# Transposed context in one whole-row transfer, and the second pair's query copied by ScalarE

## The chip, the cores and the metric

The kernel runs on the 8 cores of one Trainium2 chip. Each core takes the context of one of the two batch rows (four cores share a batch row) and a window of up to 128 tokens of it; nothing is exchanged between cores. The time is device microseconds of the slowest core, the median of several executions. A comparison of two kernels is a ratio of such times.

## The reference

One layer on `x` (2, 128, 256): cross attention to a context of 2048 rows of 128, then a state-space block, then a mixture of experts. The change lies in the first microseconds of the cross attention; cut to what matters:

```python
# xattn: 16 query heads, 8 key/value heads (a "pair" of query heads shares one)
q = (text_hidden @ Wq)                 # text_hidden = layernorm(x)
k = (vision_tokens @ Wk)               # vision_tokens = context, 2048 x 128
v = (vision_tokens @ Wv)
scores = einsum('bhtd,bhsd->bhts', q, k) / sqrt(128)
scores = where(mask, scores, -inf)
out = softmax(scores) @ v ... @ Wo
x = x + xattn(layernorm(x), ctx, mask)
x = x + ssm(layernorm(x)); x = x + moe(layernorm(x))
```

## The kernel before, in words

Every engine's program is written out by hand in issue order, and engines meet through semaphores only. Five streams matter: SyncE (SP), which issues nearly all DMAs; TensorE (PE); ScalarE (ACT); VectorE (DVE); GpSimd (POOL).

**Cross attention.** Keys are never formed. For a pair p the query of its two heads is projected (`project_q(p)`, L410, into PSUM tile `misc_ps`), copied to SBUF as `qT`, and folded with the key weights (`fold_k(p)`, L417, again into `misc_ps`): the product qk is scored directly against the transposed context. So that the product keeps its precision at a fast matmul rate, each operand is split into a rounded high part and a remainder: ACT casts the high part (`ctxT_hi`, L821; `qk_hi`, L816), DVE subtracts it (`ctxT_lo`, `qk_lo`, both L987). Pair 0 is special: its weights are folded beforehand (`fold_weights`, L399), so its product comes straight from `project_q(0)`.

There are 16 units n (one per query head), two for each pair. A unit has four score banks of 512 context columns (`bank_scores(n, j)`: three matmuls, L428, L429, L432). DVE scales and masks each bank with `pen`, a penalty row made from the mask (`mask_bank`, L996; the first half of `pen` is made on DVE at L1040, the second on ACT at L839), takes the row maximum (`unit_max`, L1001), and ACT takes one exponential over the unit's 2048 columns (`exponentials(n)`, L781). PE then transposes the probabilities (`turn_probs`, L442), ACT and DVE copy them as a high and a low part, and PE sums them against the context (L455, L461). The order of units is a fixed software pipeline: after the scores of unit 0 come `project_q(1)`, banks 0 and 1 of unit 1, `fold_k(1)`, banks 2 and 3 of unit 1, and only then `turn_probs(0, 0)`, which needs the first exponentials.

**The start.** SP issues, in this order: `x` (128 KB), the transposed context `ctx_t` in four column pieces of 512 columns (256 KB each, 2 KB of each row of 8 KB), the mask, broadcast to all partitions (256 KB), the weights of pair 1 (320 KB), the context (1 MB), and more weights. ACT's own queue issues the weights of pair 0. DVE normalises x, PE keeps itself busy with transposes of the identity (L498) and runs `fold_weights` and `project_q(0)`.

Of the kernel before, what the change touches and what calls it, by code (L numbers as in the profile page):

```python
# [16 lines left out]
P = 128  # L17
# [12 lines left out]
BANK = 512  # L30
NB = S // BANK
# [31 lines left out]
def cross_attention_ssm_moe(nc, x, live_row, ctx, ctx_t, mask, wqk, wvo, wv_t, win_t, small_by_row, small_by_head, wout_t, w1, w2, out):  # L63
    with ExitStack() as stack:
        def sem(name):
            return stack.enter_context(nc.semaphore(name))
# [10 lines left out]
        misc_ps = psum("misc_ps", [P, BANK])  # L77
# [129 lines left out]


        x_in, mask_in, vec_in = sem("x_in"), sem("mask_in"), sem("vec_in")
        ctxT_in = [sem(f"ctxT_in{j}") for j in range(NB)]  # L210
        ctx_in, wvo_in = sem("ctx_in"), sem("wvo_in")
        wqk_in = [sem(f"wqk_in{buf}") for buf in range(2)]
        win_in, wout_in, w1_in, w2_in, out_sent = sem("win_in"), sem("wout_in"), sem("w1_in"), sem("w2_in"), sem("out_sent")
# [50 lines left out]
        @block.sync  # L264
        def _(sp):
            sp.dma_start(x_sb[:], x).then_inc(x_in, 16)
            for j in range(NB):
                cols = slice(j * BANK, (j + 1) * BANK)
                sp.dma_start(ctxT_raw[:, cols], ctx_t[:, cols]).then_inc(ctxT_in[j], 16)
            sp.dma_start(mask_u8[:], mask.partition_broadcast(P)).then_inc(mask_in, 16)  # L270
            sp.dma_start(wqk_sb[:, 1], wqk[1]).then_inc(wqk_in[1], 16)
            sp.dma_start(ctx_raw[:], ctx.rearrange("(n p) v -> p n v", p=P)).then_inc(ctx_in, 16)
            sp.dma_start(wvo_sb[:], wvo[0]).then_inc(wvo_in, 16)
            sp.wait_ge(qk_ps, 1)
            sp.dma_start(wqk_sb[:, 0], wqk[2]).then_inc(wqk_in[0], 16)
            sp.dma_start(wv_last[:], wv_t).then_inc(wv_in, 16)
            sp.dma_start(by_row[:], small_by_row).then_inc(vec_in, 16)
            sp.dma_start(by_head[:].rearrange("p k h -> p (k h)"), small_by_head.partition_broadcast(P)).then_inc(vec_in, 16)
            sp.dma_start(live_cols[:], live_row.partition_broadcast(P)).then_inc(vec_in, 16)
            sp.dma_start(wout[:], wout_t.rearrange("(j p) n -> p j n", p=P)).then_inc(wout_in, 16)  # L280
            sp.dma_start(win[:], win_t.rearrange("(k p) n -> p k n", p=P)).then_inc(win_in, 16)
            sp.dma_start(w1_sb[:], w1.rearrange("(k p) g h -> p k g h", p=P)).then_inc(w1_in, 16)

            for i in range(1, NKV):
                if 2 <= i < LAST:
                    sp.wait_ge(qk_ps, i)
                    sp.dma_start(wqk_sb[:, (i + 1) % 2], wqk[i + 1]).then_inc(wqk_in[(i + 1) % 2], 16)
                sp.wait_ge(wvo_split, i)
                sp.dma_start(wvo_sb[:], wvo[i]).then_inc(wvo_in, 16)

            sp.wait_ge(pv, LAST)
            sp.dma_start(w2_sb[:], w2).then_inc(w2_in, 16)
            sp.wait_ge(res_ok, 1)
            sp.dma_start(out.rearrange("t (q c) -> q t c", q=PARTS), res[:]).then_inc(out_sent, 16)
            sp.wait_ge(out_sent, 16)
# [475 lines left out]
        def _(act):  # L771
            def high_probs(m, g):

                act.wait_ge(turned, 4 * m + g + 1)
                c = (m % 2) * P
                nc.scalar.copy(pt[(m // 2) % 2][:, 4 * g:4 * g + 4, c:c + P],  # L776
                               tr_ps[:, g % 2].rearrange("p (s t) -> p s t", s=4)).then_inc(turned_hi, 1)

            def exponentials(n):
                act.wait_ge(negmax, n + 1)  # L780
                nc.scalar.activation(probs[:, n % 2], probs[:, n % 2], ACT.Exp, bias=nmax[:, n % 2:n % 2 + 1], scale=1.0,  # L781
                                     accum_out=zsum[:, n:n + 1]).then_inc(exps, 1)
# [33 lines left out]
                nc.scalar.copy(qk_hi[:, p % 2], misc_ps[:, 0:2 * P]).then_inc(qkhi_ok, 1)  # L816

            def high_ctxT(j):
                act.wait_ge(ctxT_in[j], 16)
                js = slice(j * BANK, (j + 1) * BANK)  # L820
                nc.scalar.copy(ctxT_hi[:, js], ctxT_raw[:, js]).then_inc(ctxT_high, 1)  # L821

# [5 lines left out]
            nc.scalar.copy(folded(0), sc_ps[:, 0, 0:KT * P].rearrange("p (k d) -> p k d", k=KT)).then_inc(fold_ok[0], 1)  # L828
            act.wait_ge(xnT_ps, 1)
            nc.scalar.copy(xnT[:], tr_ps[:, 0, 0:KT * P].rearrange("p (k t) -> p k t", k=KT)).then_inc(xnT_ok, 1)  # L830
            for j in range(2):
                high_ctxT(j)
            high_qk(0)
# [7 lines left out]
            for n in range(NU):  # L841
                i, u = divmod(n, 2)
                if n == 2:
                    high_probs(0, 2)
                    high_probs(0, 3)
                    high_probs(1, 0)
                    take_q(2)
                    high_probs(1, 1)
                    high_probs(1, 2)
                    exponentials(n)  # L850
                    high_probs(1, 3)
                elif n == 3:
                    high_probs(2, 0)
                    high_probs(2, 1)
                    high_qk(2)
                    exponentials(n)
                    high_probs(2, 2)
                    high_probs(2, 3)
                elif u == 0:
                    if i >= 2:  # L860
                        high_outT(i - 2)
                    if n > 0:
                        high_probs(n - 1, 0)
                        high_probs(n - 1, 1)
                        high_probs(n - 1, 2)
                    if i >= 2:
                        high_v(i - 2)
                    if n > 0:
                        high_probs(n - 1, 3)
                    exponentials(n)  # L870
                    if 1 <= i < LAST:
                        take_q(i + 1)
                elif i == 0:
                    high_qk(1)
                    high_probs(0, 0)
                    high_probs(0, 1)
                    exponentials(n)
                else:
                    high_probs(n - 1, 0)
                    high_probs(n - 1, 1)  # L880
                    if i < LAST:
                        high_qk(i + 1)
                    high_probs(n - 1, 2)
                    high_probs(n - 1, 3)
                    exponentials(n)
                    if i == LAST:
                        high_outT(LAST - 1)
                    if i >= 2:
                        divide_y(i - 2)
# [84 lines left out]
        def _(dve):  # L974
# [66 lines left out]
            for n in range(NU):  # L1041
                i, u = divmod(n, 2)
                if u == 0 and i >= 3:
                    take_outT(i - 2)
                if n == 2:
                    low_probs(0, 0)
                    low_probs(0, 1)
                if n == 3:
                    low_probs(2, 0)
                    mask_bank(3, 3)  # L1050
                    unit_max(3)
                    low_probs(2, 1)
                    low_qk(2)
                    take_outT(0)
                    low_probs(2, 2)
                    low_probs(2, 3)
                    continue
                if n == 1:

                    dve.wait_ge(q_ps, 1)  # L1060
                    nc.vector.tensor_copy(qT[:], misc_ps[:, 0:2 * P]).then_inc(q_ok, 1)
                for j in range(NB):
                    if n == 1 and j == NB - 1:
                        low_qk(1)
                    mask_bank(n, j)
                    if j == NB - 1:
                        unit_max(n)
                    if n == 2 and j >= 2:
                        low_probs(0, j)
                    if n > 2 and u == 1:  # L1070
                        low_probs(n - 1, j)
                    if n > 2 and u == 0 and j == 1:
                        low_probs(n - 1, 0)
                        low_probs(n - 1, 1)
                    if n > 2 and u == 0 and j == 3:
                        low_probs(n - 1, 2)
                        if i >= 2:
                            low_v(i - 2)
                        low_probs(n - 1, 3)
                    if u == 1 and j == 1 and 1 <= i < LAST:  # L1080
                        low_qk(i + 1)
                if n == 2:
                    low_probs(1, 0)
                    mask_bank(3, 0)
                    low_probs(1, 1)
                    mask_bank(3, 1)
                    low_probs(1, 2)
                    mask_bank(3, 2)
                    low_probs(1, 3)
                if u == 0 and i >= 1:  # L1090
                    recip(2 * (i - 1), 2)
# [213 lines left out]
```

## Time and profile before

| | us |
|---|---|
| median of 3 runs (184.23 to 184.45) | 184.4 |
| the profiled execution | 184.75 |
| its span on the slowest core, core 6 | 183.0 |
| spans of the 8 cores | 178.7 to 183.0 |
| busy on core 6: PE, DVE, ACT, POOL | 171.9, 118.0, 102.0, 52.0 |

The span runs from the first to the last instruction of a core; the profiled execution took 1.75 us more than the longest span. PE is busy for 94% of the span of core 6.

### The profile page before, as it was taken

To read this page: it belongs to the slowest core of one execution; us is meant where nothing else is said; L and a number is where in the kernel's file an instruction comes from. 1 tells how busy PE (TensorE), PEld (TensorE's weight loads), DVE (VectorE), ACT (ScalarE), POOL (GpSimd) and SP (SyncE) were. 2 spreads that over 40 slices of the span, in tenths; PEclk is the share of its full clock that TensorE was granted. 3 is DMA by queue.
4 is the path that set the end of the run, shared out by engine and by line. 5 is a ranking of instruction groups with operands and counts; after the bars stand their busy time and mean duration, and the time that the engine had idled before them with its cause. 6 is when DMAs were issued, how large, how long until landed. Compare 5 with 4: busy or idle time off the path is not lost.

```text
span 183.0 us, 3158 instructions; the slowest of 8 cores (178.7 to 183.0 us)
## 1 busy us (share of the span) xinstructions
PE 171.9 (94%) x1171; PEld 147.8 (81%) x1171; DVE 118.0 (64%) x386; ACT 102.0 (56%) x179; POOL 52.0 (28%) x68
## 2 busy tenths in 40 slices
PE   5939999999999999999999999999999999998872
PEld 5928888878888888898889888888889898985540
DVE  1348897669396848757694878496776545853541
ACT  2253668374658556584756485657648530764540
POOL 2100999225003700640082019004601331042000
PEclk9996999999999999999999999999999999999999
DMA  4998489941200030021004000200110980000000
GB/s 127 179 257 264 83 303 360 333 196 51 96 0 2 11 136 0 2 89 58 0 0 147 0 0 2 72 0 4 25 48 16 333 338 5 4 0 0 4 0 7
DMA packets 5635, 16.25 MB, mean 89 GB/s; under 512 B 756, under 2 KB 1780, under 8 KB 5236
## 3 DMA queue, kind: packets, MB, share of 16 engines
q1 hardware_dynamic: 5476, 15.72, 27.5%
q10 hardware_dynamic: 144, 0.33, 0.5%
q8 instruction: 9, 0.15, 0.3%
q14 instruction: 6, 0.05, 0.1%
HBM read 16.02 MB, written 0.03 MB: 88 GB/s over the span
## 4 chain that ended last, share of the span: by engine, by line
PE 85%; DMA 5%; DVE 4%; issue 2%; ACT 1%; POOL 1%; SPq 0%; POOLq 0%; DVEq 0%
PE tr_ps L442 15%; PE pv_ps L455 14%; PE sc_ps L432 8%; PE sc_ps L428 8%; PE sc_ps L429 8%; PE pv_ps L461 7%; DMA ctxT_raw<-in_ctx_t 5%; PE misc_ps L410 4%; PE sc_ps L455 2%; PE misc_ps L417 2%; PE sc_ps L657 2%; PE sc_ps L762 2%; PE misc_ps L391 1%; PE misc_ps L392 1%; PE misc_ps L393 1%
## 5 line engine op out<-in xcount | busy, mean ns | idle before, releaser
L776 ACT CAST pt<-tr_ps 128x512 fp32r<-128x512 f32 x64 | 36.7, 588 | 45.9 <-PE tr_ps L442 45.8
L1007 DVE TENSOR_TENSOR pt<-tr_ps,pt 128x512 fp32r<-128x512 f32 x64 | 43.3, 687 | 16.8 <-ACT pt L776 16.7
L996 DVE CUSTOM_DVE_ANT_0 probs<-sc_ps,pen 128x512 f32<-128x512 f32 x64 | 43.2, 686 | 16.6 <-issue 16.4
L455 PE MATMUL pv_ps<-pt,ctx_hi 128*128 128x512 f32 x112 | 44.0, 418 | 0.0
L442 PE MATMUL tr_ps<-ident,probs 128*128 128x128 f32 x256 | 37.4, 273 | 0.1
L442 PEld LDWEIGHTS tr_ps<-ident,probs 128*128 128x128 f32 x256 | 30.6, 140 | 6.1 <-issue 1.0
L781 ACT ACTIVATE probs<-probs,nmax 128x2048 f32<-128x2048 f32 x16 | 32.2, 2010 | 3.7 <-DVE nmax L1001 3.2
L428 PE MATMUL sc_ps<-ctxT_hi,qk_hi 128*128 128x512 f32 x64 | 29.0, 452 | 2.7 <-ACT qk_hi L816 2.7
L461 PE MATMUL pv_ps<-pt,ctx_lo 128*128 128x256 f32 x112 | 31.4, 280 | 0.0
L328 POOL TENSOR_TENSOR outT_lo<-outT,outT_hi 128x256 fp32r<-128x256 f32 x7 | 5.1, 729 | 78.7 <-ACT outT_hi L789 78.7
L432 PE MATMUL sc_ps<-ctxT_hi,qk_lo 128*128 128x512 f32 x64 | 25.8, 404 | 0.1
L429 PE MATMUL sc_ps<-ctxT_lo,qk_hi 128*128 128x512 f32 x64 | 25.6, 400 | 0.0
L455 PEld LDWEIGHTS pv_ps<-pt,ctx_hi 128*128 128x128 f32 x112 | 21.1, 188 | 3.9 <-issue 0.3
L461 PEld LDWEIGHTS pv_ps<-pt,ctx_lo 128*128 128x128 f32 x112 | 21.2, 190 | 0.5
L428 PEld LDWEIGHTS sc_ps<-ctxT_hi,qk_hi 128*128 128x128 f32 x64 | 12.2, 191 | 4.3 <-ACT qk_hi L816 2.9
L432 PEld LDWEIGHTS sc_ps<-ctxT_hi,qk_lo 128*128 128x128 f32 x64 | 12.3, 192 | 3.3 <-DVE qk_lo L987 0.5
L429 PEld LDWEIGHTS sc_ps<-ctxT_lo,qk_hi 128*128 128x128 f32 x64 | 12.4, 194 | 1.0
L335 POOL TENSOR_TENSOR yacc<-yacc,y_new 128x256 f32<-128x256 f32 x14 | 10.3, 739 | 6.0 <-ACT y_new L805 5.5
L324 POOL TENSOR_TENSOR wvo_lo<-wvo_sb,wvo_hi 128x640 fp32r<-128x640 f32 x7 | 11.0, 1567 | 0.6
L498 PE MATMUL tr_ps<-ident 128*128 128x128 f32 x52 | 8.7, 325 | 1.9 <-POOL ident L307 1.9
L498 PEld LDWEIGHTS tr_ps<-ident 128*128 128x128 f32 x52 | 7.6, 171 | 2.0 <-POOL ident L307 1.9
L410 PEld LDWEIGHTS misc_ps<-xnT,wqk_sb 128*128 128x128 f32 x64 | 8.6, 202 | 0.7 <-ACT xnT L830 0.2
(210 smaller groups left out, 228.1 us busy)
## 6 DMA issues: line engine op xcount, KB each, us to landing
w_sb<-in_w SPq DMA_DIRECT2D x1, 3072.0 KB, 12.8
w_sb<-in_w SPq DMA_DIRECT2D x1, 2992.0 KB, 21.5
wvo_sb<-in_wvo SPq DMA_DIRECT2D x8, 320.0 KB, 3.0
wqk_sb<-in_wqk SPq DMA_DIRECT2D x7, 320.0 KB, 4.4
win<-in_win_t SPq DMA_DIRECT2D x1, 1288.0 KB, 13.7
ctxT_raw<-in_ctx_t SPq DMA_DIRECT2D x4, 256.0 KB, 9.5
wout<-in_wout_t SPq DMA_DIRECT2D x1, 512.0 KB, 10.8
wqk_sb<-in_wqk ACTq DMA_DIRECT2D x1, 320.0 KB, 3.1
```

The source lines that it names most:

```text
L410: last = nc.tensor.matmul(misc_ps[:, h * P:(h + 1) * P], wqk_sb[:, p % 2, k * 2 * P + h * P:k * 2 * P + (h + 1) * P], xnT[:, k], start=(k ...
L428: nc.tensor.matmul(sc_ps[:, j], qk_hi[:, buf, cols], ctxT_hi[:, js], start=True, stop=False)
L429: nc.tensor.matmul(sc_ps[:, j], qk_hi[:, buf, cols], ctxT_lo[:, js], start=False, stop=False)
L432: nc.tensor.matmul(sc_ps[:, j], qk_lo[:, buf, cols], ctxT_hi[:, js], start=False, stop=True).then_inc(scores, 1)
L442: last = nc.tensor.transpose(tr_ps[:, g % 2, s * P:(s + 1) * P], probs[:, m % 2, t * P:(t + 1) * P], ident[:])
L455: nc.tensor.matmul(pv_bank(s).rearrange("p (z h t) -> p z h t", z=2, h=2)[:, :, heads], ctx_hi[:, t], pt[s % 2][:, t].rearrange("p (z h t) ...
L461: last = nc.tensor.matmul(pv_bank(s)[:, 0:2 * P], ctx_lo[:, t], pt[s % 2][:, t, 0:2 * P], start=False, stop=(t == ST - 1))
L498: nc.tensor.transpose(bank[:, 0:P], ident[:], ident[:])
L776: nc.scalar.copy(pt[(m // 2) % 2][:, 4 * g:4 * g + 4, c:c + P], tr_ps[:, g % 2].rearrange("p (s t) -> p s t", s=4)).then_inc(turned_hi, 1)
L781: nc.scalar.activation(probs[:, n % 2], probs[:, n % 2], ACT.Exp, bias=nmax[:, n % 2:n % 2 + 1], scale=1.0, accum_out=zsum[:, n:n + 1]).th ...
L996: nc.vector.tensor_tensor_reduce(probs[:, n % 2, js], sc_ps[:, j], pen[:, js], SCALE, -3e38, ALU.add, ALU.max, mx[:, n % 2, j:j + 1]).then ...
L1007: nc.vector.tensor_tensor(buf[:, t4, 2 * P + c:3 * P + c], tr_ps[:, g % 2].rearrange("p (s t) -> p s t", s=4), buf[:, t4, c:c + P].bitcast ...
```

## The change

`ctx_t` comes in one DMA of whole rows with one semaphore instead of four DMAs with a semaphore each. ACT waits for that semaphore once, before the first of its four casts. And the query of pair 1, which DVE copied from PSUM ahead of the mask work of unit 1, is now copied by ACT, ahead of the exponentials of unit 0, with the helper `take_q` that serves the other pairs.

```diff
-        ctxT_in = [sem(f"ctxT_in{j}") for j in range(NB)]
+        ctxT_in = sem("ctxT_in")
...
-            for j in range(NB):
-                cols = slice(j * BANK, (j + 1) * BANK)
-                sp.dma_start(ctxT_raw[:, cols], ctx_t[:, cols]).then_inc(ctxT_in[j], 16)
+            sp.dma_start(ctxT_raw[:], ctx_t).then_inc(ctxT_in, 16)
...
             def high_ctxT(j):
-                act.wait_ge(ctxT_in[j], 16)
...
+            act.wait_ge(ctxT_in, 16)
             for j in range(2):
                 high_ctxT(j)
             high_qk(0)
...
+                    if n == 0:
+                        take_q(1)
                     exponentials(n)
...
-                if n == 1:
-
-                    dve.wait_ge(q_ps, 1)
-                    nc.vector.tensor_copy(qT[:], misc_ps[:, 0:2 * P]).then_inc(q_ok, 1)
```

SP's program at its start, before. `x_sb` is x, `ctxT_raw` the transposed context, `mask_u8` the mask:

```order
L266 DMA x_sb<-in_x 128x256
L269 DMA ctxT_raw<-in_ctx_t 128x512 x4
L270 DMA mask_u<-in_mask 128x2048
L271 DMA wqk_sb<-in_wqk 128x640
L272 DMA ctx_raw<-in_ctx 128x16x128
```

And SP's program there now:

```order
L266 DMA x_sb<-in_x 128x256
L267 DMA ctxT_raw<-in_ctx_t 128x2048
L268 DMA mask_u<-in_mask 128x2048
L269 DMA wqk_sb<-in_wqk 128x640
L270 DMA ctx_raw<-in_ctx 128x16x128
```

Four issues became one; what follows is in the same order.

ACT's program from the first copy to the casts of the first probabilities, before:

```order
L830 COPY xnT<-tr_ps 128x256
L821 CAST ctxT_hi<-ctxT_raw 128x512 x2
L816 CAST qk_hi<-misc_ps 128x256
L821 CAST ctxT_hi<-ctxT_raw 128x512 x2
L839 ACTIVATE pen<-mask_u,masked_bias 128x1024
L781 ACTIVATE probs,zsum<-probs,nmax 128x2048
L816 CAST qk_hi<-misc_ps 128x256
L776 CAST pt<-tr_ps 128x4x128 x2
```

And now, with the changed kernel's line numbers:

```order
L827 COPY xnT<-tr_ps 128x256
L818 CAST ctxT_hi<-ctxT_raw 128x512 x2
L814 CAST qk_hi<-misc_ps 128x256
L818 CAST ctxT_hi<-ctxT_raw 128x512 x2
L837 ACTIVATE pen<-mask_u,masked_bias 128x1024
L810 COPY qT<-misc_ps 128x256
L779 ACTIVATE probs,zsum<-probs,nmax 128x2048
L814 CAST qk_hi<-misc_ps 128x256
L774 CAST pt<-tr_ps 128x4x128 x2
```

The copy of `qT` stands between the penalty row and the first exponentials.

DVE's program from the end of unit 0 into unit 1, before:

```order
L1001 TENSOR_REDUCE nmax<-mx 128x1
L1061 COPY qT<-misc_ps 128x256
L994 MEMSET taker 128x1
L996 ISA probs,mx<-sc_ps,pen 128x512
L996 ISA mx 128x1
```

And now, with the same line numbers up to there, less the copy:

```order
L1001 TENSOR_REDUCE nmax<-mx 128x1
L994 MEMSET taker 128x1
L996 ISA probs,mx<-sc_ps,pen 128x512
L996 ISA mx 128x1
L994 MEMSET taker 128x1
```

The mask work of unit 1 follows the maximum of unit 0 directly. The orders of PE and POOL hold the same rows as before.

## Rows read from the trace of the kernel before

**Rows 1.** The page's first line.
```profile
span 183.0 us, 3158 instructions; the slowest of 8 cores (178.7 to 183.0 us)
```

**Rows 2.** Span and granted TensorE clock, four of the eight cores.
```profile
core 0: 181.2 us, clock 0.999
...
core 4: 178.7 us, clock 1.000
...
core 6: 183.0 us, clock 0.991
core 7: 179.9 us, clock 1.000
```

**Rows 3.** Timeline of core 6: start, length, engine, line [idle before <-releaser].
```profile
3.75 0.43 DVE L977 BATCH_NORM_STATS2 stats<-x_sb 128x6 f32<-128x256 f32 x1 [3.75 <-DMA x_sb<-in_x]
...
11.08 0.62 ACT L821 CAST ctxT_hi<-ctxT_raw 128x512 fp32r<-128x512 f32 x1 [2.94 <-DMA ctxT_raw<-in_ctx_t]
11.61 0.36 ACT L816 CAST qk_hi<-misc_ps 128x256 fp32r<-128x256 f32 x1
11.73 0.69 DVE L987 TENSOR_TENSOR ctxT_lo<-ctxT_raw,ctxT_hi 128x512 fp32r<-128x512 f32 x1 [2.87 <-ACT ctxT_hi L821]
...
12.02 0.50 PE L428 MATMUL sc_ps<-ctxT_hi,qk_hi 128*128 128x512 f32 x1 [2.71 <-ACT qk_hi L816]
...
12.34 0.42 DVE L987 TENSOR_TENSOR qk_lo<-misc_ps,qk_hi 128x256 fp32r<-128x256 f32 x1
...
13.22 1.15 ACT L839 ACTIVATE pen<-mask_u,masked_bias 128x1024 bf16<-128x1024 uint8 x1 [0.21 <-DMA mask_u<-in_mask]
...
13.88 0.69 DVE L1040 TENSOR_SCALAR pen<-mask_u 128x1024 bf16<-128x1024 uint8 x1
...
16.39 1.47 PE L410 MATMUL misc_ps<-xnT,wqk_sb 128*128 128x128 f32 x8
...
17.56 2.01 ACT L781 ACTIVATE probs<-probs,nmax 128x2048 f32<-128x2048 f32 x1 [3.19 <-DVE nmax L1001]
```

**Rows 4.** Timeline of core 4, the fastest, from the penalty row on.
```profile
10.97 0.69 DVE L1040 TENSOR_SCALAR pen<-mask_u 128x1024 bf16<-128x1024 uint8 x1
...
14.37 0.41 DVE L1061 COPY qT<-misc_ps 128x256 f32<-128x256 f32 x1
...
14.48 2.01 ACT L781 ACTIVATE probs<-probs,nmax 128x2048 f32<-128x2048 f32 x1 [2.40 <-DVE nmax L1001]
...
14.84 0.70 PE L417 MATMUL misc_ps<-qT,wqk_sb 128*128 128x256 f32 x2 [0.25 <-DVE qT L1061]
...
16.49 0.35 ACT L816 CAST qk_hi<-misc_ps 128x256 fp32r<-128x256 f32 x1
...
16.76 1.04 PE L442 MATMUL tr_ps<-ident,probs 128*128 128x128 f32 x8
```

**Rows 5.** The first exponentials on core 0 and on core 7.
```profile
16.86 2.01 ACT L781 ACTIVATE probs<-probs,nmax 128x2048 f32<-128x2048 f32 x1 [2.37 <-DVE nmax L1001]
15.53 2.01 ACT L781 ACTIVATE probs<-probs,nmax 128x2048 f32<-128x2048 f32 x1 [2.37 <-DVE nmax L1001]
```

**Rows 6.** The tile ctxT_raw on core 6: its four issues, and their time to landing.
```profile
L269 SPq DMA_DIRECT2D ctxT_raw<-in_ctx_t x4: 408/432/432, 1.2 to 2.6; - x4
...
DMA to landing us min/median/max: 5.5/9.5/9.7
```

**Rows 7.** Core 6 by stretches: engines' busy time, granted clock, DMA share, GB/s.
```profile
4.00:9.00 5.00, 4.98 (x31) 4.79 (x30) 2.04 (x6) 1.26 (x3) 0.82 (x2) 1.00 0.93 171
12.00:14.00 2.00, 1.92 (x7) 1.31 (x8) 2.00 (x5) 1.79 (x3) 0.00 (x0) 0.96 1.01 326
14.00:16.00 2.00, 2.00 (x7) 1.51 (x6) 1.96 (x9) 0.37 (x1) 0.00 (x0) 0.50 0.73 216
```

**Rows 8.** Waits of core 4 up to 16 us: total, times, longest.
```profile
DVE stats L977 <- DMA x_sb<-in_x: 4.7, 1, 4.7
...
PE misc_ps L417 <- DVE qT L1061: 0.3, 1, 0.3
```

## The prediction

> **What bounds the kernel now.** I read the page first, then the spans of all cores, then the start of the slowest and of the fastest core in order of time, and last the landings and DMA rates of that start.
>
> The span of the slowest core is 183.0 us [rows 1], but the cores, which do the same work, lie between 178.7 and 183.0 [rows 2]. So something that differs from core to core costs up to 4.3 us. The reader can find it by subtracting the start of the first exponentials from the span: core 4, 178.7 - 14.48 = 164.2; core 7, 179.9 - 15.53 = 164.4; core 0, 181.2 - 16.86 = 164.3 [rows 2, 4, 5]. Everything behind the first exponentials is a fixed train of 164.3 us, and a core's span is decided in its first 15 to 18 us. Only core 6 has more: 183.0 - 17.56 = 165.4 [rows 2, 3], 1.1 us extra. There PE stood idle for 2.71 us before its first score matmul, and the granted clock then shows 0.50, which is 1.2 of 2.4 GHz, in the stretch from 14 to 16 us [rows 3, 7]. Its scores and the query projection of pair 1 came late by that.
>
> What decides the first exponentials on core 6? Going back: they start 3.68 us after DVE's penalty row (13.88 to 17.56); on core 4 it is 3.51 (10.97 to 14.48), four banks of masking and the maximum [rows 3, 4]. The penalty row on core 6 did not wait for the mask, which ACT could use at 13.22; DVE was still busy with low halves of the transposed context, a chain that began when piece 1 of `ctx_t` landed: cast at 11.08, low half at 11.73, penalty row at 13.88 [rows 3]. The chain is 2.80 us from the landing. So the slowest core is bound by the landing of piece 1 at 11.08, which ACT awaited 2.94 us.
>
> And why did that piece land at 11.08? The four pieces were issued from 1.2 to 2.6 us and took 5.5 to 9.7 us to land, the last of them until about 2.6 + 9.7 = 12.3 [rows 6]. x had landed at 3.75 [rows 3]. In 4 to 9 us, while pieces came in, the DMA engines show a share of 0.93 busy but only 171 GB/s; in 12 to 14 us, with context and weights coming in, a share of 1.01 brings 326 GB/s [rows 7]. The engines were occupied, not starved: the packets of the pieces, 2 KB out of rows of 8 KB, held them about twice as long per byte.
>
> **The change part by part.**
>
> *One transfer instead of four.* Same bytes, 4 x 256 KB = 1.05 MB, same place in the queue. Three issues of 0.43 us fall away on SP [rows 6]; the shortest way from issue to landing is 5.5 us, so the queue on the DMA engines, not SP, is what they waited for, and I cost these issues at nothing; the mask and what stands behind it are issued 1.3 us earlier, into the same queue. Let T be the landing of the whole. Bounds for T on core 6: at the rate of its later stretch 3.75 + 1.05/0.326 = 3.75 + 3.2 = 7.0; at the rate of the stretch with the pieces 3.75 + 1.05/0.171 = 9.9; and no change at all, each DMA engine as late with its rows as it was with its share of the fourth piece, 12.3 [rows 3, 6, 7]. I take T = 8.5 for the slowest core: nearest to the first bound, since whole rows are contiguous as the later loads are, plus 1.5 us because x itself comes up to a microsecond later on other cores (4.7 on core 4 [rows 8]) and one engine out of 16 is always last.
>
> The Trainium skill (DMA: Bandwidth & Descriptors, section Bandwidth) has a table in which one transfer of 1 MB keeps the engines busy for 6.15 us. By it T would be 3.75 + 6.15 = 9.9, the same as my second bound; no stretch before shows one such transfer of whole 8 KB rows alone, and it enters no term here.
>
> *What follows T.* All four casts now wait for T, so the cast and the low half of bank 0, which lay under the wait for piece 1, come onto the path. From rows 3: cast 0 at T; casts follow each other by 0.53 (11.08 to 11.61), so the query cast is at T + 1.06 and PE's first scores at T + 1.06 + 0.41 = T + 1.47; DVE's low halves start at T + 0.65 and follow by 0.61 each, so one more makes the penalty row T + 2.80 + 0.61 = T + 3.41. First exponentials: T + 3.41 + 3.51 = T + 6.92. Span: T + 6.9 + 164.3 = T + 171.2. The mask must be there by T + 3.4; it stands right behind in the queue, and on core 6 it was usable 13.22, 0.9 after the last piece (12.3). It hides.
>
> There is a floor: PE is only done with x, the weight fold and `project_q(0)` at 12.02 - 2.71 = 9.31 [rows 3]. With T below 7.8 it is this that starts the scores, 2.7 us earlier than now, and the rest moves with it: exponentials at 13.88 - 2.7 + 3.5 = 14.7, span 179.0. That is what core 4 has today (178.7).
>
> With T = 8.5: 179.7. PE idles for 8.5 + 1.47 - 9.31 = 0.7 us, so the stretch at half clock and its 1.1 us should not come.
>
> *The query copy.* On DVE it is 0.41 us and stands between the maximum of unit 0 and the masking of unit 1; PE waited for it 0.3 us on core 4 [rows 4, 8]. On ACT it runs in the time in which ACT waits for the maximum (2.40 us on core 4 [rows 4]), so it costs ACT nothing if the projection is over by then. On core 6 `project_q(1)` was over at 16.39 + 1.47 = 17.86, 5.84 us behind the first scores at 12.02, of which 1.1 was the half clock; at full clock that is T + 1.47 + 4.74 = T + 6.2, and the copy 0.4 later, T + 6.6, against exponentials at T + 6.9: it fits by 0.3. PE then has no wait at `fold_k(1)`. But the gain has a cap: the transposes of unit 0 began at 16.76 and need the exponentials, which were over by 16.49 [rows 4]. So 0.2 us. If the cover is gone, as it would have been on core 6 today (projection over at 17.86, maximum in time for 17.56), the exponentials start 0.7 us later, at about 18.3. What is queued behind them on ACT is the cast of `qk_hi` for pair 1, and for that DVE and PE wait.
>
> *Sum.* Slowest span 179.7 - 0.2 = 179.5. The profiled execution stood 1.75 above its span, 181.25, and 0.35 above the median of the runs; against the median that is 180.9. I add 0.3 for the weights of pair 0, which share the DMA engines with the context and will find longer packets ahead of them while the projection, on the floor's chain, waits for them. Forecast **181.2 us**, 1.7% below 184.4.
>
> **The rivals.**
>
> *A, part of the gain:* the rate improves less, T about 9.9. Span 181.1 - 0.2, time 180.9 + 1.4 = 182.3, or with the half clock back (PE idle 2.1 us, less than the 2.71 of core 6 today) up to 183.4. For it: the cores compete for the same memory at this moment, whatever the form of the packets. Against: they also compete at 12 to 14 us, where 326 GB/s came.
>
> *B, slower:* the packets' form does not matter and the whole lands when the fourth piece landed, T = 12.3. Then the early piece's overlap is lost for nothing: 171.2 + 12.3 = 183.5, PE idles 4.5 us, the 1.1 us at half clock stays, the query copy on ACT gains nothing: 184.6 span, 184.6 + 1.4 = 186.0 us. It decides from T = 11.0 on (171.2 + 11.0 + 1.1 - 0.2 = 183.1, today's span). For it: DMA engines were 0.93 busy in 4 to 9 us, and one late engine is enough to hold one semaphore; against it the rate of rows 7.
>
> *C, the query copy blocks ACT:* when the weights of pair 1 or the scores come late, the exponentials start up to 0.7 us later. Added to the forecast 181.9; still faster.
>
> *D, a wait in place of the one removed:* pair 0's weights come on ACT's queue while 8 KB packets occupy the engines. The Trainium skill (the same page, section Queues, rings and completion order) says that an engine alternates between queues by whole packets. By it a weight packet can wait behind a context packet four times as large; it speaks against the change, and the trace before shows only the alternation with 2 KB packets. Worked out from rows: a packet of 8 KB at 326/16 = 20 GB/s holds an engine 0.4 us; two or three of them in turn are 0.8 to 1.2 us on the chain to the floor, which would be 179.0 + 1.2 = 180.2, time 181.6. It is inside the range.
>
> *E, nothing to see:* T just near 11; 184.0 to 184.8.
>
> **How the numbers follow.** Forecast with C and D inside it 0.60 (own range 180.2 to 182.2), A 0.15, B 0.16, E 0.09. A measurement of this kernel tells about 0.2% from no change, 184.0 to 184.8. Faster holds the forecast and A, 0.75; within 0.2% 0.08; slower B and a part of E, 0.17. The range leaves out B and a little below: its low end is the floor with the copy's gain, 179.0 - 0.2 + 1.4 = 180.2, less 0.3 for scatter, 179.9; its high end reaches over E, 184.6.
>
> **What would show it.** In the changed kernel's profile: the rate in 4 to 9 us near 300 GB/s on core 6 instead of 171; ACT's first cast of the context near 7.5 to 8.5 us, with four casts in a row around the query cast; PE's first scores near 10; no stretch at 0.50 clock; the first exponentials at 15 to 15.5 on the slowest core; spans of the cores closer together, still exponentials + 164.3 less 0.2; no wait of PE at `fold_k(1)`. The prediction is wrong if the first cast waits beyond 11 us, or if the exponentials start behind a late query copy.

## The result, and the profile after

| | before | after |
|---|---|---|
| median, 12 runs of each on the same chip | 183.76 us | 184.5 us |
| ratio after to before, 95% interval | | 1.0046 (1.0024 to 1.0068) |
| profiled execution, its longest span | 184.75, 183.0 us | 184.83, 183.1 us |

The change made the kernel slower by 0.46%; the forecast was 181.2 us, faster. The 12 runs of before have a lower median than the three that the forecast started from (184.4 us), so even the same time would have been less of a gain than it counted. One of the changed kernel's 12 runs, 203.46 us with two cores at a mean clock of 0.84 and 0.85, was in a slower state of the chip and is left out of the ratio.

First the page of the changed kernel: its first line, and the granted clock in 40 slices of 4.6 us, lower in the third and fourth.

```profile
span 183.1 us, 3156 instructions; the slowest of 8 cores (180.5 to 183.1 us)
...
PEclk9987999999999999999999999999999999999999
```

The spans are closer together, as forecast, but because the fast cores are gone: 180.5 to 183.1 where [rows 1] has 178.7 to 183.0. Span and granted clock of each core after:

```profile
core 0: 181.0 us, clock 1.000
core 1: 182.1 us, clock 0.991
core 2: 181.9 us, clock 0.991
core 3: 180.5 us, clock 1.000
core 4: 180.6 us, clock 1.000
core 5: 182.3 us, clock 0.991
core 6: 183.1 us, clock 0.991
core 7: 181.5 us, clock 0.991
```

There are two groups. Three cores at a mean clock of 1.000 end at 180.5 to 181.0; five at 0.991 end at 181.5 to 183.1. In [rows 2] core 6 has 0.991, and before had only two such cores in all. Each is a core with a stretch at 0.50 clock. Core 6 after by stretches, and below it one stretch of core 7:

```profile
4.00:9.00 5.00, 4.80 (x32) 4.20 (x30) 1.60 (x5) 0.74 (x2) 0.82 (x2) 1.00 1.01 211
9.00:12.00 3.00, 0.14 (x2) 0.00 (x0) 0.36 (x1) 1.01 (x2) 0.00 (x0) 1.00 0.95 79
...
14.00:16.00 2.00, 2.00 (x6) 1.56 (x5) 1.96 (x7) 0.48 (x1) 0.00 (x0) 0.50 1.04 289
```

```profile
9.00:12.00 3.00, 1.17 (x4) 0.72 (x5) 2.15 (x4) 2.79 (x6) 0.00 (x0) 0.98 1.02 327
```

The columns are those of [rows 7]. From 4 to 9 us the rate of core 6 rose from 171 to 211 GB/s, not to 300; the mean of the eight cores rose from 198 (148 to 235) to 229 (184 to 276). From 9 to 12 us PE does 0.14 us of work, and from 14 to 16 us it has the lower clock level, 1.2 GHz. The two rates from 9 to 12 us belong to two kinds of core: 79 to 124 GB/s on cores 0, 3, 4 and 6, 322 to 327 on the others, with the DMA engines busy for 0.81 to 0.97 and 1.00 to 1.05. On the first kind the mask is still coming in; the experiment on the mask takes this up. The start of core 6 in order of time:

```profile
4.61 0.43 DVE L977 BATCH_NORM_STATS2 stats<-x_sb 128x6 f32<-128x256 f32 x1 [4.61 <-DMA x_sb<-in_x]
...
7.49 1.02 PEld L408 LDWEIGHTS misc_ps<-xnT,wqk_sb 128*128 128x128 f32 x8 [0.21 <-ACT xnT L827]
...
8.54 0.60 PE L496 MATMUL tr_ps<-ident 128*128 128x128 f32 x4
10.99 1.14 ACT L818 CAST ctxT_hi<-ctxT_raw 128x512 fp32r<-128x512 f32 x2 [3.55 <-DMA ctxT_raw<-in_ctx_t]
...
12.47 0.66 PE L426 MATMUL sc_ps<-ctxT_hi,qk_hi 128*128 128x512 f32 x1 [3.33 <-ACT qk_hi L814]
...
14.38 0.68 DVE L1040 TENSOR_SCALAR pen<-mask_u 128x1024 bf16<-128x1024 uint8 x1
...
16.96 1.05 PE L408 MATMUL misc_ps<-xnT,wqk_sb 128*128 128x128 f32 x8
...
17.96 0.16 DVE L1001 TENSOR_REDUCE nmax<-mx 128x1 f32<-128x4 f32 x1
18.05 0.37 ACT L810 COPY qT<-misc_ps 128x256 f32<-128x256 f32 x1 [3.57 <-PE misc_ps L408]
...
18.32 2.01 ACT L779 ACTIVATE probs<-probs,nmax 128x2048 f32<-128x2048 f32 x1
```

T is, as in the prediction, the landing of the whole transfer, read from ACT's first cast. Against [rows 3]: the whole is usable at T = 10.99, when before only its second quarter was (11.08). PE's idle time grew from 2.71 to 3.33 us, the penalty row went from 13.88 to 14.38, the first exponentials from 17.56 to 18.32. The first casts on the eight cores, in core order, are at 9.86, 9.58, 9.47, 8.63, 9.48, 9.85, 10.99 and 9.21, a mean of 9.6.

Core 3, where T was lowest, shows another wait:

```profile
8.63 1.14 ACT L818 CAST ctxT_hi<-ctxT_raw 128x512 fp32r<-128x512 f32 x2 [1.21 <-DMA ctxT_raw<-in_ctx_t]
...
12.78 0.69 DVE L1040 TENSOR_SCALAR pen<-mask_u 128x1024 bf16<-128x1024 uint8 x1 [0.66 <-DMA mask_u<-in_mask]
...
14.98 0.37 ACT L810 COPY qT<-misc_ps 128x256 f32<-128x256 f32 x1 [1.05 <-PE misc_ps L408]
...
16.10 0.16 DVE L1001 TENSOR_REDUCE nmax<-mx 128x1 f32<-128x4 f32 x1
...
16.29 2.01 ACT L779 ACTIVATE probs<-probs,nmax 128x2048 f32<-128x2048 f32 x1 [0.94 <-DVE nmax L1001]
...
18.44 0.77 PE L440 MATMUL tr_ps<-ident,probs 128*128 128x128 f32 x5 [0.30 <-ACT probs L779]
```

Here the penalty row waited for the mask until 12.78, 0.66 us beyond the low halves: below T = 9.4 there was nothing to win on this core. And PE waits 0.30 us for the exponentials before its first transposes, the cap that the forecast put on the query copy.

### The profile page after: what moved, and what is told of

It is laid out like the page before. It is cut to its first block, busy times and chain, and to the rows that moved or that the text cites. A ratio compares the mean times of both kernels' runs of the same rounds, so it can differ in the third digit from the quotient of the medians.

```text
span 183.1 us, 3156 instructions; the slowest of 8 cores (180.5 to 183.1 us)
## 1 busy us (share of the span) xinstructions
PE 171.2 (93%) x1171; PEld 146.8 (80%) x1171; DVE 117.5 (64%) x385; ACT 102.0 (56%) x180; POOL 52.0 (28%) x68
## 4 chain that ended last, share of the span: by engine, by line
PE 85%; DMA 5%; DVE 4%; issue 2%; ACT 1%; POOL 1%; POOLq 0%; SPq 0%; DVEq 0%
PE tr_ps L440 15%; PE pv_ps L453 14%; PE sc_ps L426 9%; PE sc_ps L430 8%; PE sc_ps L427 8%; PE pv_ps L459 7%; DMA ctxT_raw<-in_ctx_t 5%; PE misc_ps L408 3%; PE sc_ps L453 2%; PE misc_ps L415 2%; PE sc_ps L655 2%; PE sc_ps L760 2%; PE misc_ps L390 1%; PE misc_ps L391 1%; PE misc_ps L389 1%
## 5 line engine op out<-in xcount | busy, mean ns | idle before, releaser
L496 PE MATMUL tr_ps<-ident 128*128 128x128 f32 x52 | 8.2, 314 | 1.9 <-POOL ident L305 1.9
L320 POOL TENSOR_TENSOR wvo_hi<-wvo_sb,zero 128x640 fp32r<-128x640 f32 x7 | 8.8, 1252 | 0.7 <-DMA wvo_sb<-in_wvo 0.7
```

The costliest lines, as they stand in the source:

```text
L496: nc.tensor.transpose(bank[:, 0:P], ident[:], ident[:])
```

## The experiments

A "core-run" below is one core in one timed run; it counts as at the lower clock when its mean clock was 0.992 or less. In 119 runs of the kernel before, over all these comparisons, 95 of 952 core-runs were, 10%; in 11 runs of the changed kernel 34 of 88, 39%, and the slowest core was one of them in all 11. The time of a run stands 1.67 to 1.79 us above its longest span in all of these.

**One part alone: the transfer.** The changed kernel with the query copy back on DVE.

```diff
-                    if n == 0:
-                        take_q(1)
                     exponentials(n)
...
+                if n == 1:
+                    dve.wait_ge(q_ps, 1)
+                    nc.vector.tensor_copy(qT[:], misc_ps[:, 0:2 * P]).then_inc(q_ok, 1)
```

> Half of the change: the transposed context in one whole-row transfer, the query of pair 1 still copied by VectorE. Theory 1 (the loss comes from the transfer: the cast and low half of bank 0 no longer lie under the wait, the landing of the whole is about that of the old second piece on the slowest core, and the half clock comes on more cores): ratio to the kernel before 1.002 to 1.006, first exponentials at landing + 6.9 at full clock. Rival (the transfer is a gain and the query copy on ScalarE costs more than it): ratio 0.997 to 1.000.

184.25 us, ratio 1.0010 (0.9981 to 1.0038). T was 8.9 to 10.5, 32 of 96 core-runs were at the lower clock. The interval includes no change, and the ratio lies between what the two theories expected, so the time alone decides nothing. The clock count speaks for the first: 33% against 10%. In its profile the slowest core is core 5. Here DVE copies the query, and ACT has nothing to copy before the exponentials:

```profile
10.22 1.14 ACT L818 CAST ctxT_hi<-ctxT_raw 128x512 fp32r<-128x512 f32 x2 [2.39 <-DMA ctxT_raw<-in_ctx_t]
...
11.71 0.47 PE L426 MATMUL sc_ps<-ctxT_hi,qk_hi 128*128 128x512 f32 x1 [2.17 <-ACT qk_hi L814]
...
17.44 0.16 DVE L999 TENSOR_REDUCE nmax<-mx 128x1 f32<-128x4 f32 x1
17.53 0.42 DVE L1059 COPY qT<-misc_ps 128x256 f32<-128x256 f32 x1
17.63 2.01 ACT L779 ACTIVATE probs<-probs,nmax 128x2048 f32<-128x2048 f32 x1 [3.92 <-DVE nmax L999]
```

The exponentials are at T + 7.4 instead of T + 6.9, and PE was idle for 2.17 us before the scores: the gap and the half clock come with the transfer, without the query copy on ACT.

**The other part alone: the query copy on ACT**, with the four pieces.

```diff
+                    if n == 0:
+                        take_q(1)
                     exponentials(n)
```

> The other half: four column pieces as before, the query of pair 1 copied by ScalarE ahead of the first exponentials. Theory 1: at full clock 0.2 us gained, at half clock on the slowest core the exponentials wait for the copy 0.2 to 0.7 us; the two nearly cancel: ratio 0.999 to 1.002. Rival (the copy on ScalarE is what costs): ratio 1.003 or more, with the slowest core's exponentials starting right behind the copy.

183.73 us, ratio 0.9989 (0.9954 to 1.0023): no change that can be told. 12 of 96 core-runs were at the lower clock, as often as before. The trains behind the first exponentials were 164.2 to 164.3 us, where [rows 2, 4, 5] give 164.2 to 164.4: at most 0.1 us of the 0.2 came.

**The idle time of PE filled.** Fourteen more transposes of the identity behind the projection; nothing that is computed changes. The transfer is the changed kernel's.

```diff
-..., WARM_Q, ... = 14, 4, 4, 6, ...
+..., WARM_Q, ... = 14, 4, 18, 6, ...
```

> The changed kernel with 14 more identity transposes on TensorE behind the projection of pair 0 (18 instead of 4), which fill about 1.5 us of the idle time before the first scores. Theory 1 (the half clock, and behind it the late query copy, is most of the loss): no core shows 0.50 clock, spans of first exponentials + 164.2, ratio to the kernel before 0.993 to 0.998. Rival (the landing alone decides, and the half clock costs nothing since VectorE's chain sets the exponentials): ratio unchanged, 1.003 to 1.006.

183.18 us, ratio 0.9975 (0.9940 to 1.0010). The intervals of this and of the changed kernel (1.0024 to 1.0068), each against before run beside it, don't meet: the filling took back the loss. 1 of 96 core-runs was at the lower clock. Core 6:

```profile
10.02 1.14 ACT L818 CAST ctxT_hi<-ctxT_raw 128x512 fp32r<-128x512 f32 x2 [2.05 <-DMA ctxT_raw<-in_ctx_t]
...
13.41 0.68 DVE L1040 TENSOR_SCALAR pen<-mask_u 128x1024 bf16<-128x1024 uint8 x1
...
15.84 0.37 ACT L810 COPY qT<-misc_ps 128x256 f32<-128x256 f32 x1 [2.33 <-PE misc_ps L408]
...
16.92 2.01 ACT L779 ACTIVATE probs<-probs,nmax 128x2048 f32<-128x2048 f32 x1 [0.70 <-DVE nmax L1001]
```

T is still late, 10.02. But the exponentials are at T + 6.90, the number forecast, and the query copy ends 0.7 us before them. On the cores of the changed kernel at full clock it is the same (core 0: copy over at 16.05, exponentials at 16.76). The late query copy is a result of the half clock.

**The same filling in the kernel before.**

> The kernel before with the same 14 more identity transposes. Theory 1: the half clock of its slowest cores (1.1 us on core 6 in its profile) goes: ratio 0.994 to 0.998, about as much as the changed kernel gains from them or a bit less. Rival: 1.000, because TensorE's own idle time is no cause of the half clock or the half clock is hidden.

183.10 us, ratio 0.9961 (0.9930 to 0.9993), 0 of 96 core-runs at the lower clock. So filling gives to both kernels, 0.4% to before and 0.7% to the changed one, each against its own ratio; with the clock out of the way the two stand at means of 183.24 (changed) and 183.14 us (before), which these runs can't tell apart.

**The transfer with nothing behind it.** SP waits for the landing before it issues the mask and the rest. The time is no test of the change, since the mask is late by construction.

```diff
             sp.dma_start(ctxT_raw[:], ctx_t).then_inc(ctxT_in, 16)
+            sp.wait_ge(ctxT_in, 16)
             sp.dma_start(mask_u8[:], ...)
```

> The changed kernel, but SyncE issues the mask and all that follows only when the transposed context has landed. It shows how long the one transfer takes with nothing queued behind it; the whole time is not of interest, the mask comes later. Theory 1 (what stands behind it in the queue slows it): landing at 7 to 8 us on all cores instead of 8.6 to 11.0. Rival (it is slow by itself, as all eight cores read at once): landing unchanged, 8.5 to 10.5 us.

One run, 186.76 us. The first cast of the context stood at 8.48 to 8.91 us on seven cores; on core 5 it stood at 9.39, 0.2 after the landing. That is the second theory, not the 7 to 8 us of the first. Core 6:

```profile
8.60 1.14 ACT L819 CAST ctxT_hi<-ctxT_raw 128x512 fp32r<-128x512 f32 x2 [1.35 <-DMA ctxT_raw<-in_ctx_t]
...
13.15 0.69 DVE L1041 TENSOR_SCALAR pen<-mask_u 128x1024 bf16<-128x1024 uint8 x1 [1.08 <-DMA mask_u<-in_mask]
```

So 8.5 us, the forecast's T for the slowest core with all the traffic, is what the fastest core gets with nothing behind the context. What SP issues behind it adds about 0.9 us on the mean of the eight cores (9.63 against 8.77, one profile of each) and 2.4 on core 6. The bound of 7.0, from the rate in 12 to 14 us, isn't reached even then.

**The form of the pieces.** The kernel before, with each of the four pieces laid out contiguously in memory: same packets of 2 KB, same four waits, no 8 KB stride.

```diff
-                sp.dma_start(ctxT_raw[:, cols], ctx_t[:, cols]).then_inc(ctxT_in[j], 16)
+                sp.dma_start(ctxT_raw[:, cols], ctx_t[j]).then_inc(ctxT_in[j], 16)
...
-        ctx_t=ctx[b].T
+        ctx_t=ctx[b].T.reshape(P, NB, BANK).transpose(1, 0, 2)
```

> The kernel before, its four pieces of the transposed context stored piece by piece in DRAM, so that each piece is one contiguous block of 256 KB, while the packets stay at 2 KB. Theory 1 of the prediction (2 KB out of rows of 8 KB is what held the DMA engines): the second piece lands at about 6 us on every core, the last at 8, ratio 0.99. Rival (the stride has nothing to do with it): landings as before, second piece 7 to 11 us, ratio 1.000.

182.67 us, ratio 0.9956 (0.9914 to 0.9997), a gain, but not the 0.99 that was expected. The second piece lands at 6.8 to 7.95 us, the last at 8.8 to 10.1; before it was 7.2 to 11.1 and 9.7 to 12.3. The pieces on core 6, to be read beside [rows 6] (5.5/9.5/9.7), and its rate beside [rows 7] (171):

```profile
DMA to landing us min/median/max: 4.6/5.9/6.5
```

```profile
4.00:9.00 5.00, 4.06 (x29) 3.39 (x28) 2.18 (x6) 1.78 (x4) 0.82 (x2) 1.00 1.00 269
```

Core 6 flatters this kernel, since its mask comes late before and early here. Sorted by that, the rate from 4 to 9 us is 174 GB/s on the four cores with a late mask and 222 on the others before, 205 and 267 with contiguous pieces, and 194 and 265 with the changed kernel's rows of 8 KB. So it was not the 2 KB of a packet that made the pieces slow, but the stride between the packets: contiguous packets of 2 KB come about as fast as those of 8 KB, and the first quarter can be used before the last has come. And the stride is the smaller part: none of the three forms comes near 326 GB/s at this moment. The Trainium skill (DMA: Bandwidth & Descriptors, section Latency and other measured facts) reports lower rates for rows at a pitch that is a large power of two, 207 GB/s at 512 KiB and 164 at 2 MiB. No run here has such a pitch; here it is 8 KB, and eight cores read at once. With these pieces four cores then wait for the mask until 12.3 to 12.95.

**In between, with the gap filled.** Two kernels with the query on ACT and `WARM_Q` 18: one keeps the four strided pieces, one has two halves of 4 KB rows.

```diff
-            for j in range(NB):
-                cols = slice(j * BANK, (j + 1) * BANK)
+            for j in range(2):
+                cols = slice(j * 2 * BANK, (j + 1) * 2 * BANK)
```

> Four pieces as before, the query copy on ScalarE, 14 more identity transposes: the parts that helped, put together. Theory 1: half clock gone, so the query copy never holds the exponentials; train 164.2 on every core; ratio to the kernel before 0.994 to 0.998. Rival: 0.999 to 1.001, the copy's gain under 0.1 us and the mask's landing as the only bound.

> As the kernel with four pieces, query copy on ScalarE and more transposes, but with two column halves of 4 KB rows instead of four pieces of 2 KB. Theory 1 (longer packets bring the bytes sooner, while the first half still lets casts and low halves of banks 0 and 1 lie under the wait): first half lands at 6.5 to 8 us, second by 10, exponentials as early as the mask allows, ratio 0.992 to 0.997. Rival (the first half lands as late as the second piece did, so nothing is gained): 0.996 to 1.001.

183.33 us, 0.9984 (0.9955 to 1.0014), and 183.24 us, 0.9976 (0.9948 to 1.0004). With the clock held up and the mask as it is, pieces, halves and one transfer (0.9975) are one result. The gains expected of the pieces (0.994 to 0.998) and of the halves (0.992 to 0.997) did not come.

**The mask.** In the profiles of both kernels the mask lands late on one core of each pair (0/1, 2/3, 4/5, 6/7): after, at 12.3 to 12.9 us on cores 0, 3, 4 and 6, at 9.85 to 10.5 on the others. Every partition reads the same 2 KB row of memory. Two kernels read 128 copies of it instead.

```diff
-            sp.dma_start(mask_u8[:], mask.partition_broadcast(P)).then_inc(mask_in, 16)
+            sp.dma_start(mask_u8[:], mask).then_inc(mask_in, 16)
...
-        mask=mask[b]
+        mask=np.broadcast_to(mask[b], (P, S))
```

> The kernel before with the mask as 128 rows in DRAM. Its mask landed at 10.9 to 13.3 us and set the penalty row on six of eight cores. Theory 1: mask by 11.5 everywhere, slowest core then bound by the pieces of the context, ratio 0.992 to 0.998. Rival: landings as before, ratio 1.000.

182.21 us, ratio 0.9925 (0.9895 to 0.9954), for one changed line in the kernel and one in the layout of its input. The mask lands at 10.6 to 11.85 on all cores, the context's pieces come earlier too, and PE idles little. The slowest of its cores, core 7 with a span of 179.9 us (the others 179.2 to 179.7):

```profile
11.87 1.15 ACT L839 ACTIVATE pen<-mask_u,masked_bias 128x1024 bf16<-128x1024 uint8 x1 [0.47 <-DMA mask_u<-in_mask]
12.05 0.69 DVE L1040 TENSOR_SCALAR pen<-mask_u 128x1024 bf16<-128x1024 uint8 x1
...
15.55 2.01 ACT L781 ACTIVATE probs<-probs,nmax 128x2048 f32<-128x2048 f32 x1 [2.53 <-DVE nmax L1001]
```

> The changed kernel, its mask stored in DRAM as 128 equal rows, one for each partition, instead of one row of 2 KB that all partitions read; same bytes, same packets. In the changed kernel the mask landed at 9.9 to 10.5 us on one core of each pair (0 and 1, 2 and 3, and so on) and at 12.3 to 12.9 on the other. Theory 1 (many reads of one 2 KB stretch while the other core of the pair streams are what is slow, and they also hold the DMA engines that still bring the context): mask at 10 to 11 on all cores, context by 9.5 on all, ratio to the kernel before 0.995 to 1.000 instead of 1.005. Rival (the slow half of the pair is slow whatever it reads): mask at 12.3 or later on four cores as before, ratio 1.003 to 1.006.

183.70 us, ratio 0.9998 (0.9979 to 1.0018). T fell to 8.7 to 9.6 (a mean of 9.23 instead of 9.63) and no core waited for the mask, and still 31 of 96 core-runs were at the lower clock and the slowest core was one of them in every run counted. Core 4, the slowest of its profile:

```profile
9.48 1.14 ACT L818 CAST ctxT_hi<-ctxT_raw 128x512 fp32r<-128x512 f32 x2 [2.66 <-DMA ctxT_raw<-in_ctx_t]
...
10.97 0.47 PE L426 MATMUL sc_ps<-ctxT_hi,qk_hi 128*128 128x512 f32 x1 [2.45 <-ACT qk_hi L814]
...
16.89 0.37 ACT L810 COPY qT<-misc_ps 128x256 f32<-128x256 f32 x1 [3.91 <-PE misc_ps L408]
17.16 2.02 ACT L779 ACTIVATE probs<-probs,nmax 128x2048 f32<-128x2048 f32 x1
```

This is the clearest look at the whole change. In these surroundings it costs 0.7% (0.9998 against 0.9925, intervals apart), and 1.0 us on the mean of all cores (180.89 against 179.86), although T is earlier than in the changed kernel.

**Contiguous pieces, the query on ACT, then the mask in rows as well.**

> Four pieces, each contiguous in DRAM, and the query copy on ScalarE, VectorE's copy gone. Theory 1 (the packed pieces leave TensorE no idle time long enough for the half clock, so the copy on ScalarE is hidden and gains 0.1 us): ratio 0.994 to 0.997, the slowest core bound by the mask at 12.4 to 13. Rival (packed pieces were no real gain): 0.998 to 1.001.

> The same with the mask as 128 rows: all that should be good together. Theory 1: penalty row at 10.4 to 11.5 on every core, exponentials at 14 to 15, slowest span 178.5 to 179.5, ratio 0.984 to 0.991, faster than both kernels. Rival (the mask's half of the pair is slow by bandwidth, not by address): 0.994 to 0.997 as without the rows.

182.65 us, 0.9959 (0.9928 to 0.9990), and 182.71 us, 0.9910 (0.9878 to 0.9941). The second is the fastest by its ratio, though not told from 0.9925. Its profile shows what is late next: the weights of pair 0 land at 5.8 and 6.4 us on cores 0 and 6, which end at 180.9 and 181.4, while core 2 ends at 178.3.

**Whole, strided and contiguous in the same clean surroundings.** Three kernels with the mask in rows, the query on ACT, pair 0's weights issued by SP right behind x, and enough transposes to leave PE no gap (`WARM_Q` 16, 8, 4).

```diff
+            sp.dma_start(wqk_sb[:, 0], wqk[0]).then_inc(wqk_in[0], 16)
...
-            act.dma_start(wqk_sb[:, 0], wqk[0]).then_inc(wqk_in[0], 16)
```

> One transfer of whole rows, query copy on ScalarE, mask as 128 rows, weights of pair 0 issued by SyncE between x and the context, 16 identity transposes in place of 4. Theory 1 (a core's end is the landing of the whole + 171.1 once the clock is full): landing 9 to 9.8 us, core spans 180.2 to 181, slowest near 181, ratio 0.992 to 0.996. Rival (the one transfer is fine without its surroundings): ratio as that of the pieces, 0.985 to 0.990.

> The same with the four strided pieces and 8 identity transposes. Theory 1 (casts and low halves of banks 0 and 1 lie under the wait for the others, worth 0.6 to 1.3 us on most cores): core spans near 179.5, ratio 0.985 to 0.991. Rival: equal to the one transfer within 0.1%.

> The same with contiguous pieces and the 4 transposes as before. Theory 1 (in the kernel with contiguous pieces and mask rows two of eight cores were 2 us late because the weights of pair 0 landed at 5.8 and 6.4 us between faster context packets): no core with the projection late, core spans 178.2 to 179.5, ratio 0.980 to 0.987, the fastest of all. Rival (the weights behind x delay the fold by their own length): 0.988 to 0.992, no better than before.

| transfer | median us | ratio (95%) | mean span of a core | last byte landed, mean of the profile's cores |
|---|---|---|---|---|
| whole | 183.20 | 0.9989 (0.9962 to 1.0015) | 180.80 | 9.50 |
| strided pieces | 182.84 | 0.9975 (0.9943 to 1.0006) | 180.39 | 10.82 |
| contiguous pieces | 182.56 | 0.9944 (0.9909 to 0.9978) | 179.40 | 9.44 |

At most 3 core-runs in 88 had the lower clock, so the half clock is out of this comparison. The last column repeats what the rates said: 2 KB packets without the stride are all there as early as 8 KB rows, with the stride 1.3 us later. T of the whole is 9.4 to 9.7 on all cores. Against strided pieces a core loses 0.4 us on the mean, against contiguous ones 1.4. The ratios of whole and strided overlap; the order is that of the core means. All three missed what was expected of them (0.992 to 0.996, 0.985 to 0.991, 0.980 to 0.987). Moving the weights brought nothing beyond the 0.9910 above: behind x on SP's queue those of pair 0 landed at 4.0 to 6.0 us, a mean of 5.3 with pieces, against a mean of 4.7 in the kernel before. That holds back the kernels with pieces, which have early bytes to use, and not the whole, so the price of the whole is probably understated here.

## Why the prediction was wrong

**The step that failed is T**, and with it the sentence that the half clock should not come. The forecast took 8.5 us for the slowest core, between 7.0 and 9.9, nearest to the first bound. It was 10.99. The first bound carried a rate of another stretch (12 to 14 us, 326 GB/s) into the start, and the 171 GB/s of the start were put down to short packets, from one core of eight. The runs showed four things in its place: the stride and not the length was the pieces' burden; without the stride the mean rate of the start was still only 229 to 236 GB/s; 8 KB rows with nothing behind them land at 8.5 us at best; and what is issued behind them adds about 0.9 us more on the mean. Part of that is the mask: with its 128 rows T came down from 9.63 to 9.23 on the mean, and the latest of the eight from 10.99 to 9.57. Why the start is slower than 12 to 14 us in every form stays open.

The Trainium skill's 6.15 us for a transfer of 1 MB (DMA: Bandwidth & Descriptors, section Bandwidth), by which T would be 9.9, came nearer than the rate chosen, though the page gives it for one core alone and an issue from GpSimd. Here it was 10.99 - 4.61 = 6.38 us from x to T on core 6, and 4.5 to 6.4 us on the eight cores, a mean of 5.2.

**The half clock.** The floor at 9.31 was right: PE was done with the projection and its transposes at 12.47 - 3.33 = 9.14. The error was in what follows from a T that isn't below 7.8: every core, not only the slowest, waits for the whole, and PE's idle time before the scores lies at 1.0 to 3.3 us on all of them. Five of eight then went to the lower clock. In the 11 runs the cores at the lower clock ended at a mean of 182.2 us, the others at 180.7. Filling the gap brought 39% of core-runs to 1% and the ratio from 1.0046 to 0.9975. This is shown. What exactly tips a core isn't: after, core 1 was idle for 1.44 us and went to the lower clock, core 0 for 1.56 and did not. Core 1 had waited longer for x (5.10 us), and PE was busy for 4.35 of the 5 us from 4 to 9, on core 0 for 4.93; it fits that earlier gaps count too, but no run separated them.

**The sum on core 6**, forecast 179.5 and measured 183.1, 3.6 too much:

| term | forecast | measured | difference |
|---|---|---|---|
| T | 8.5 | 10.99 | 2.5 |
| T to the first exponentials | 6.92 | 7.33 | 0.4 |
| exponentials to the end | 164.1 | 164.8 | 0.7 |

The second and third rows hold the half clock, which the forecast had at nothing, and the query copy, which it had as a gain of 0.2. The 0.3 us added for the weights of pair 0 didn't come on this path: the projection at 7.49 waited 0.21 us for ACT's copy of `xnT`, not for weights.

**What held.** The penalty row at T + 3.41: 14.38 - 10.99 = 3.39 on core 6, 13.41 - 10.02 = 3.39 with the gap filled. The exponentials at T + 6.92 at full clock: 6.90. The train of 164.3: 164.2 on cores at full clock. Core 6 also fits the rule that the change decides from T = 11.0 on: it had 10.99 and ended 0.1 above before. But that sets one bad draw against another. The kernel as a whole lost at a mean T of 9.6, because the half clock came there too. That the mask hides behind T held on the slowest core and failed on core 3, by 0.66 us.

**The query copy.** Its gain, 0.2 us, was 0.1 at most (trains 164.2 instead of 164.3). Rival C, that it blocks ACT, came true on the cores at half clock: on core 6 the maximum was there at 17.96 + 0.16 = 18.12, and the exponentials, which follow it by 0.03 on core 3, began at 18.32, 0.17 late. The part alone is within its interval of no change.

**The rivals.** What came is the mechanism of A, a partial gain in rate with the half clock back, on all cores but with T on one core at E's place. A's price was 182.3 to 183.4 and E's 184.0 to 184.8; the 184.5 measured is within E's, and within the forecast's wide range, and yet slower than before, because before measured beside it was 183.76. Of B came the loss of the early piece's overlap, the long idle time and the half clock, but not its T of 12.3. D did not come: the weights of pair 0 landed at a mean of 4.65 us on the eight cores, and before at 4.66. Of 35 runs of before the slowest core was at the lower clock in 19, with a mean of 184.4 us, and in the others the mean was 183.0. The profiled core 6, at half clock, was the worse of before's two cases, and a forecast that mends only that core has the other as its base.

**What is left open.** Each part alone lies within its interval of no change, so the loss in time is shown only for the two together, with the mask as it is and with the mask in rows; that the transfer is its source rests on the clock counts (33% with it alone, 12% with the query copy alone) and on the core means of the last three kernels. How much of the difference between strided pieces and the whole remains at full clock, 0.1 to 0.4 us, isn't settled.

## What to carry to other kernels

One wait for the whole costs every core the overlap that the pieces gave, and makes of many short waits one long gap; ask what TensorE's clock does with that gap before asking what the bytes do. Take a transfer's rate from the same moment of the program, with the same neighbours in the queue, from all cores, and not from a later stretch of one. If pieces are slow, lay them out contiguously before joining them; and where cores differ, count on all cores and several runs how often each case comes, since a profile shows one draw of it.

## What the hardware showed that was not expected

- **One row read by 128 partitions** is slow on one core of each pair of neighbours: the mask lands at 12.3 to 12.9 us there and at 9.85 to 10.5 on the other. With 128 copies it lands by 10.7 on every core of the changed kernel (8 cores), and before gains 0.75%. From 9 to 12 us the DMA engines of the cores with the late mask were busy for 0.81 to 0.97 and moved 79 to 124 GB/s, the others' 322 to 327.
- **A dip in the rate at the start.** With nothing issued behind the context, every core moved 377 to 431 GB/s from 3 to 4 us and 81 to 189 from 4 to 5. The lines are those of core 1. In the kernel before and the changed one most cores have such a dip between 4 and 7 us. Why is open.

```profile
3.00:4.00 1.00, 1.00 (x7) 1.00 (x6) 0.14 (x1) 0.00 (x0) 0.00 (x0) 1.00 1.61 389
4.00:5.00 1.00, 1.00 (x8) 1.00 (x7) 0.63 (x3) 0.00 (x0) 0.22 (x1) 1.00 0.63 82
5.00:6.00 1.00, 1.00 (x10) 0.84 (x9) 0.41 (x1) 0.37 (x1) 0.60 (x2) 1.00 1.10 213
```
